# Attention outputs merged on VectorE and GpSimd instead of transposed on TensorE, and hops issued on ScalarE's queue

**Profile.** The page is one execution under the profiler, slowest core; times in us unless marked ns, Lnnn a source line. Parts: engine busy times, 40 slices in busy tenths (PEclk is TensorE's granted clock), DMA queues, the critical chain, the costliest instruction groups (busy, mean ns, idle before and its releaser), DMA issues.

```text
span 227.1 us, 5646 instructions; the slowest of 8 cores (222.7 to 227.1 us)
## 1 busy us (share of the span) xinstructions
PE 212.0 (93%) x2170; PEld 162.3 (71%) x2170; DVE 153.4 (68%) x400; ACT 134.7 (59%) x211; POOL 137.4 (60%) x145
## 2 busy tenths in 40 slices
PE   7998969967999899999799999999999989999994
PEld 5887667747878667977687787778776677776663
DVE  4453737671477988768775798687899887573181
ACT  2220742261386556796578767967868895955611
POOL 0001894881979598997699398929867707207040
PEclk9999979995899999999999999999999999999999
DMA  6969799779975921299784121030010000010011
GB/s 90 111 167 142 107 126 133 129 154 104 116 192 72 148 52 50 57 114 149 95 140 96 50 59 34 30 85 0 3 49 25 3 25 16 0 38 0 4 36 36
DMA packets 16765, 17.25 MB, mean 76 GB/s; under 512 B 1620, under 2 KB 14536, under 8 KB 16738
## 3 DMA queue, kind: packets, MB, share of 16 engines
q1 hardware_dynamic: 16738, 16.89, 44.3%
HBM read 8.48 MB, written 1.61 MB: 44 GB/s over the span
## 4 chain that ended last, share of the span: by engine, by line
PE 59%; DMA 12%; POOL 9%; DVE 8%; issue 4%; SPq 4%; ACT 2%; POOLq 0%; DVEq 0%
PE ln L752 11%; PE pv L869 9%; PE st L847 7%; DMA x_pack<-x_stage 5%; PE sa L817 4%; DMA pixels_beside<-in_x 4%; PE st L852 3%; PE ffn L922 3%; DMA qkv_sb<-in_qkv_weights 3%; PE ffn L904 3%; PE qkv L933 3%; PE pv L882 3%; POOL x_stage L322 2%; PE qkv L800 2%; SPq L277 2%
## 5 line engine op out<-in xcount | busy, mean ns | idle before, releaser
L612 DVE TENSOR_REDUCE row_max<-sa 100x4 fp32r<-100x788 f32 (+1 forms) x64 | 62.4, 975 | 22.5 <-PE sa L817 22.3
L484 ACT ACTIVATE probs<-st 100x792 f32<-100x792 f32 (+1 forms) x64 | 53.1, 830 | 27.8 <-PE st L852 26.4
L336 POOL TENSOR_TENSOR rstd<-var,neg_half 100x4 f32<-100x4 f32 (+1 forms) x19 | 17.5, 921 | 53.6 <-DVE var L574 53.4
L752 PE MATMUL ln<-wtok_sb,x_pack 126*100 126x128 f32 x280 | 39.1, 296 | 6.3 <-DMA x_pack<-x_stage 6.3
L752 PEld LDWEIGHTS ln<-wtok_sb,x_pack 126*100 126x100 f32 x280 | 35.4, 183 | 8.9 <-DMA x_pack<-x_stage 5.0
L322 POOL COPY x_stage<-pixels 84x980 f32<-84x980 f32 (+1 forms) x18 | 31.5, 1772 | 5.9 <-DMA x_pack<-x_stage 5.9
L847 PE MATMUL st<-q_hl,k_hi 32*100 32x198 f32 (+1 forms) x256 | 33.3, 290 | 0.3 <-ACT probs L484 0.2
L847 PEld LDWEIGHTS st<-q_hl,k_hi 32*100 32x100 f32 (+1 forms) x256 | 20.9, 158 | 15.0 <-issue 8.4
L852 PE MATMUL st<-q_max,k_lo 32*100 32x198 f32 (+1 forms) x256 | 28.3, 250 | 0.0
L817 PE MATMUL sa<-k_hi,q_hl 32*100 32x198 f32 (+1 forms) x256 | 27.2, 289 | 0.9 <-DVE row_max L612 0.9
L869 PE MATMUL pv<-probs,v 97*32 97x198 f32 (+1 forms) x512 | 25.7, 334 | 0.1
(11 more groups left out here) (99 smaller groups left out, 366.7 us busy)
## 6 DMA issues: line engine op xcount, KB each, us to landing
pixels<-in_x SPq DMA_DIRECT2D x42, 150.1 KB
x_pack<-x_stage SPq DMA_DIRECT2D x26, 162.4 KB
x_pack<-x_stage SPq DMA_DIRECT2D x14, 129.9 KB
pixels_beside<-in_x SPq DMA_DIRECT2D x6, 150.1 KB
out<-out_sb SPq DMA_DIRECT2D x7, 100.0 KB
out<-out_sb SPq DMA_DIRECT2D x7, 96.0 KB
x_pack<-probs SPq DMA_DIRECT2D x2, 162.4 KB
wtok_sb<-in_wtok SPq DMA_DIRECT2D x1, 315.0 KB
```

The costliest lines, as they stand in the source:

```text
L336: nc.gpsimd.tensor_tensor(rstd[i][:, at], var[i][:, at], neg_half[:, at], ALU.pow)\
L484: nc.scalar.activation(probs[m][0:KEYS[kt], kt, 2 * jp:2 * jp + 2, :], both_banks(ST, KEYS[kt]), ACT.Exp, scale=DK ** -0.5).then_inc(exp_r ...
L612: nc.vector.reduce_max(row_max[m][0:rows, qt, 64 * jp:64 * jp + 64].rearrange("p (j c) -> p j c", j=2)[:, :, DK:DK + G], both_banks(SA, ro ...
L752: last = mm(psum[0:rows, c:c + D], x_pack[n % 2][0:k, m, t, t0:t0 + rows], wtok_sb[0:k, t, :], start=t == 0, stop=t == STEPS - 1)
```

**Timings so far.**

| | before |
|---|---|
| median of 3 runs | 229.13 us (228.14 to 231.39) |
| the profiled execution | 228.9 us, its slowest core's span 227.1 us |
| TensorE busy | 212.0 us (93%) |
| VectorE busy | 153.4 us (68%) |
| ScalarE busy | 134.7 us (59%) |
| GpSimd busy | 137.4 us (60%) |
| granted TensorE clock, mean of the core | 0.977 |
| chain that ended last, largest shares | PE 59%, DMA 12%, POOL 9%, DVE 8% |

**Computes.**

```python
def tok(img, W, b, token, pos):            # img (B, 3, 196, 196)
    patches = img.reshape(Bn, C, 14, 14, 14, 14).transpose(0, 2, 4, 1, 3, 5).reshape(Bn, 196, 588)
    tokens = einsum('bsd,hd->bsh', patches, W) + b
    return concatenate([cls, tokens], axis=1) + pos
def attn(latent, ...):
    Q, K, V = [einsum('bnd,hdk->bhnk', latent, w) + bias[None, :, None, :] for ...]
    P = softmax(einsum('bhqk,bhmk->bhqm', Q, K) / 16 ** 0.5, axis=-1)
    out = einsum('bhqm,bhmk->bhqk', P, V)
    return transpose(out, (0, 2, 3, 1)).reshape(b, n, d) @ out_w.T
def ffn(x, W1, b1, W2, b2):
    h = gelu(x @ tril(W1).T + b1)
    return h @ tril(W2).T + b2
h = tok(x, ...)
h = h + attn(layernorm(h), ...)
h = h + ffn(layernorm(h), ...)
```

**Change tried.**

- The hops of pairs 2 to 7 are issued by ScalarE, between its computations, and no longer by SyncE. SyncE's list now has only loads, early hops and stores.
- `weigh_v` takes, for the second group, columns of v shifted by 16, so that its heads stand on the upper 16 of each 32 partitions and the sums on the lower 16. ScalarE copies PV times a mask of the lower halves (`keep_low`); VectorE adds PV with its two groups exchanged, times a mask of the upper halves (`merge`). The first half of `merged` then holds all outputs, the second half all sums, each on the other 16 partitions of its 32; a shuffle brings the sums to their outputs and a reciprocal follows (`swap`). GpSimd multiplies (`divide`), and ScalarE adds the bias from SBUF (`keep_attn`). The rows of the projection's weights are reordered on the host to match.
- `turn_output` and `turn_back` are gone. `transpose_max` and `weigh_v`, which reuse PV, wait for the merge and no longer for `keep_attn`.
- All five lists have new orders. TensorE's has 139 filling products (before: 128); behind `weigh_v(0, 0, 1)` there are 58 (before: 43).

```diff
-        o_sb = sb("o_sb", [128, G * W])
-        inv = sb("inv", [100, 2, G, Q4])
-        o_tok = sb("o_tok", [100, 2, D])
+        low_half = sb("low_half", [128, G, W])
+        merged = sb("merged", [128, G, W])
+        sums = sb("sums", [128, W])
+        inverse = sb("inverse", [128, W])
+        weighted = sb("weighted", [128, W])
...
+        swap_halves = [(r + DK) % 32 for r in range(32)]
+
+        def outputs():
+
+            return PV[:, 0:G * W].rearrange("p (g t) -> p g t", g=G)
...
-            def hop(n, s):
-
-                sp.wait_ge(packed, SHIFTS * (n - 2) + s + 1)
-                upto(sp, tok_done, ln_count(n - 1))
-                for m in range(2):
-                    sp.dma_start(x_pack[n % 2][ROWS * s:ROWS * (s + 1), m, 0:steps(s), :],
-                                 x_stage[rows_of(m), s, 0:steps(s), :]).then_inc(hops_in[n % 2], 16)
-
...
-            load(0, 0); load(0, 1); load_embedding(); hop_early(0, 0); load_place(); load_tokens(); hop_early(0, 1)
-            load(1, 0); load_qkv(); load(1, 1); hop_early(1, 0); load(2, 0); load(2, 1); hop_early(1, 1); load(3, 0)
-            hop(2, 0); hop(2, 1); hop(2, 2); load(3, 1); load(4, 0); load(4, 1); hop(3, 0); hop(3, 1); hop(3, 2)
-            load_ffn(); load(5, 0); hop(4, 0); load(5, 1); hop(4, 1); hop(4, 2); hop(5, 0); load(6, 0); load(6, 1)
-            hop(5, 1); hop(5, 2); load(7, 0); hop(6, 0); load(7, 1); store(0); hop(6, 1); hop(6, 2); hop(7, 0)
-            hop(7, 1); hop(7, 2); store(1); store(3); store(2); store(4); store(5); store(6); store(7, 0); store(7, 1)
+            load(0, 0); load(0, 1); load_place(); load_tokens(); hop_early(0, 0); load_embedding(); hop_early(0, 1)
+            load(1, 0); load_qkv(); load(1, 1); hop_early(1, 0); load(2, 0); hop_early(1, 1); load(2, 1); load(3, 0)
+            load(3, 1); load(4, 0); load_ffn(); load(4, 1); load(5, 0); load(5, 1); load(6, 0); load(6, 1); load(7, 0)
+            load(7, 1); store(1); store(0); store(3); store(2); store(5); store(4); store(6); store(7, 0); store(7, 1)
 
...
+            def divide(n, m):
+
+                image = 2 * n + m
+                pool.wait_ge(merged_ready, image + 1)
+                pool.wait_ge(inverse_ready, image + 1)
+                upto(pool, attn_ready, image)
+                nc.gpsimd.tensor_tensor(weighted[:, :], merged[:, 0, :], inverse[:, :], ALU.mult).then_inc(weighted_ready, 1)
+
...
+            inverse_deviation(0, 2); normalise(0, 2); divide(0, 0); pack(4, 0); pack(4, 1); pack(4, 2); q_split(2, 0)
+            divide(0, 1); k_split(2, 0); low_part_of_k(1, 1, 1); q_split(2, 1); low_part_of_k(2, 0)
+            inverse_deviation(0, 3); normalise(0, 3); pack(5, 0); k_split(2, 1); inverse_deviation(1, 0)
...
+            def hop(n, s):
+
+                act.wait_ge(packed, SHIFTS * (n - 2) + s + 1)
+                upto(act, tok_done, ln_count(n - 1))
+                for m in range(2):
+                    nc.scalar.dma_start(x_pack[n % 2][ROWS * s:ROWS * (s + 1), m, 0:steps(s), :],
+                                 x_stage[rows_of(m), s, 0:steps(s), :]).then_inc(hops_in[n % 2], 16)
 
...
-            def copy_o(n, m):
+            def keep_low(n, m):
 
                 act.wait_ge(pv_done, 2 * n + m + 1)
-                upto(act, turn_done, 2 * n + m)
-                nc.scalar.activation(o_sb[:, :], PV[:, 0:G * W], ACT.Copy).then_inc(o_ready, 1)
+                if n == 0 and m == 0:
+                    act.wait_ge(tokens_in, 16)
+                upto(act, merged_ready, 2 * n + m)
+                nc.scalar.activation(low_half[:, :, :], outputs(), ACT.Copy, scale=mask_lo).then_inc(low_half_ready, 1)
 
             def keep_attn(n, m):
 
-                act.wait_ge(unturn_done, 2 * n + m + 1)
+                act.wait_ge(weighted_ready, 2 * n + m + 1)
                 upto(act, oproj_done, n)
-                nc.scalar.activation(attn[:, m, :], PV[:, 0:W], ACT.Identity, bias=vb_c).then_inc(attn_ready, 1)
+                nc.scalar.activation(attn[:, m, :], weighted[:, :], ACT.Identity, bias=vb_c).then_inc(attn_ready, 1)
 
...
+            pack_early(0, 0, 2); pack_early(0, 1, 2); pack_early(1, 0, 2); keep_xhat(0, 0); keep_q(0, 0); keep_k(0, 0)
+            k_high(0, 0, 0); q_high(0, 0, 0); q_high(0, 1, 0); keep_xhat(0, 1); k_high(0, 1, 0); keep_q(0, 1)
+            pack_early(1, 1, 2); keep_k(0, 1); v_out(0); k_high(0, 0, 1); q_high(0, 0, 1); k_high(0, 1, 1)
+            q_high(0, 1, 1); keep_xhat(1, 0); exp(0, 0, 0); keep_k(1, 0); k_high(1, 0, 0); exp(0, 0, 1); hop(2, 0)
+            keep_q(1, 0); q_high(1, 0, 0); keep_xhat(1, 1); exp(0, 0, 2); keep_q(1, 1); hop(2, 1); k_high(1, 1, 0)
+            keep_k(1, 1); q_high(1, 1, 0); hop(2, 2); exp(0, 0, 3); q_high(1, 0, 1); exp(0, 1, 0); k_high(1, 0, 1)
+            keep_low(0, 0); exp(0, 1, 1); v_out(1); k_high(1, 1, 1); q_high(1, 1, 1); hop(3, 0); exp(0, 1, 2)
+            hop(3, 1); hop(3, 2); exp(0, 1, 3); keep_low(0, 1); exp(1, 0, 0); keep_xhat(2); exp(1, 0, 1); keep_k(2)
+            keep_q(2); keep_attn(0, 0); hop(4, 0); hop(4, 1); q_high(2, 0); hop(4, 2); k_high(2, 0); keep_attn(0, 1)
...
-            def divide(n, m):
-
-                dve.wait_ge(turn_done, 2 * n + m + 1)
-                turned = PV[0:100, :].rearrange("p (t g j r) -> p t g j r", t=2, g=G, j=Q4)
-                nc.vector.reciprocal(inv[:, :, :, :], turned[:, :, :, :, DK]).then_inc(inv_ready, 1)
-                dve.wait_ge(inv_ready, 2 * n + m + 1)
-                nc.vector.tensor_tensor(
-                    o_tok[:, :, :].rearrange("p t (h d) -> p (t h) d", d=DK),
-                    PV[0:100, :].rearrange("p (a r) -> p a r", r=32)[:, :, 0:DK],
-                    inv[:, :, :, :].rearrange("p t g j -> p (t g j)").unsqueeze(2).to_broadcast([100, 16, DK]),
-                    ALU.mult).then_inc(o_tok_ready, 1)
+            def merge(n, m):
+
+                image = 2 * n + m
+                dve.wait_ge(low_half_ready, image + 1)
+                dve.wait_ge(pv_done, image + 1)
+                upto(dve, weighted_ready, image)
+                upto(dve, sums_ready, image)
+                nc.vector.scalar_tensor_tensor(out=merged[:, :, :], in0=outputs()[:, ::-1, :], scalar=mask_hi,
+                                               in1=low_half[:, :, :], op0=ALU.mult, op1=ALU.add).then_inc(merged_ready, 1)
+
+            def swap(n, m):
+
+                image = 2 * n + m
+                dve.wait_ge(merged_ready, image + 1)
+                upto(dve, inverse_ready, image)
+                nc.vector.stream_shuffle(sums[:, :], merged[:, 1, :], swap_halves).then_inc(sums_ready, 1)
+                dve.wait_ge(sums_ready, image + 1)
+                upto(dve, weighted_ready, image)
+                nc.vector.reciprocal(inverse[:, :], sums[:, :]).then_inc(inverse_ready, 1)
 
...
+            maximum(1, 0, 2); merge(0, 0); spread_q(1, 1, 1); swap(0, 0); mask_ffn_weights(); maximum(1, 0, 3)
+            place(2); statistics(0, 2); add_max(1, 0); maximum(1, 1, 0); maximum(1, 1, 1); maximum(1, 1, 2)
+            merge(0, 1); spread_q(2, 0); spread_k(2, 0); spread_k(2, 1); spread_q(2, 1); swap(0, 1); maximum(1, 1, 3)
+            place(3); statistics(0, 3); add_max(1, 1); maximum(2, 0, 0); residual(0); maximum(2, 0, 1)
...
                 image = 2 * n + m
                 pe.wait_ge(max_ready, 4 * image + 4)
-                upto(pe, attn_ready, image - 1)
+                upto(pe, merged_ready, image - 1)
                 upto(pe, q_max_ready, image)
                 for qt, (t0, rows) in enumerate(TILE):
...
                 if g == 0:
                     pe.wait_ge(exp_ready, 4 * image + 4)
                     pe.wait_ge(v_ready, n + 1)
-                    upto(pe, attn_ready, image)
+                    upto(pe, merged_ready, image)
                     if image + 1 < B:
                         pe.wait_ge(q_max_ready, image + 2)
                 for kt in range(2):
+                    heads = v[n % NQ][0:KEYS[kt], m, kt, :, :].rearrange("p h c -> p (h c)")
                     for j in range(Q4):
-                        last = mm(PV[32 * j:32 * j + 32, g * W:(g + 1) * W],
-                                  v[n % NQ][0:KEYS[kt], m, kt, 4 * g + j, :],
+                        c = 32 * (4 * g + j) - DK * g
+                        last = mm(PV[32 * j:32 * j + 32, g * W:(g + 1) * W], heads[:, c:c + 32],
                                   probs[m][0:KEYS[kt], kt, j, g * W:(g + 1) * W],
                                   start=kt == 0, stop=kt == 1)
                 if g == 1:
                     last.then_inc(pv_done, 1)
-
-            def turn_output(n, m):
-
-                pe.wait_ge(o_ready, 2 * n + m + 1)
-                for g in range(G):
-                    for tt, (t0, rows) in enumerate(LAP):
-                        c = (G * tt + g) * 128
-                        last = mm(PV[0:rows, c:c + 128], o_sb[:, g * W + t0:g * W + t0 + rows], ident_sb[:, :],
```

(105 more changed lines are left out.)

167 lines of the change are left out of this document (54 added, 113 removed).

**Forecast.** Behind the first 60 us TensorE was taken to bound the kernel: 13.3 us of transposes saved less 6.5 us of added fills leaves 6.8 us, so 222.3 us; with 0.7 us for waits 223 us, 80% between 217.5 and 230.

**Effect.** New time over old: 1.160, so slower.

The changed kernel takes 268.2 us (median of 4, 266.3 to 270.5) against 229.7 us before (median of 4, 228.1 to 231.4): it is 38.5 us slower. The ratio is 1.160, 95% interval 1.144 to 1.176; it compares only executions in the faster of the chip's two states, and so is not the quotient of the two medians. The profiled execution took 270.5 us; its slowest core has a span of 268.7 us, the other seven 253.1 to 266.4 us, where before all eight lay between 222.7 and 227.1 us. The granted clock of TensorE differs with them: 0.826 in the mean of the slowest core, 0.844 to 0.913 in the others, against 0.962 to 0.985 before.

A forecast was written before the change was run, and what follows sets the result against it.

The forecast's parts named there:

- TensorE bounds the kernel and loses 13.3 us of transposes, less 6.5 us of added filling products: TensorE's list over 16 images: two transpose steps per image leave, 15 filling products come, leaving 6.8 us won.
- a shuffle and a longer reciprocal of some 0.3 us each by estimate, so 0.55 us more: VectorE's division per image: with a merge of 0.62 us, less 0.42 + 0.25 us lost, 9 us more in all.
- I take 0.7 us for waits: Whole kernel: allowance for waits, added to 222.3 us to give 223 us.
- mostly before 150 us, where it has slack: ScalarE's issue of 18 hops: 13.5 us more if each costs 0.75 us, falling mostly where ScalarE has room.
- way to the other side: ScalarE's hops: late exponentials, late hop of pair 2, 13.5 us reaching TensorE, giving 236 us; any slower result had 0.13.
- stays about as long: Last image's chain: length about unchanged, its two TensorE steps being replaced by a shuffle and a GpSimd product.
- GpSimd's 16 products: GpSimd's list: it gets 16 products, named among what other engines take on, with no time of their own.

**Why the prediction was wrong.**

The changed kernel took 268.2 us instead of 229.7 us. The main cause of these 38.5 us is VectorE's reciprocal on 128x198 sums, and most of its price was paid in the last four images, where TensorE's clock fell to half: with a copy in its place, and nothing else changed, the kernel took 247.7 instead of 268.2 us, and one such reciprocal per image, added to the kernel before, took that from 231.2 to 265.2 us. The second cause, nearly as large, is that the hops wait in ScalarE's list: with the hops back in SyncE's list and the feed-forward weights loaded right behind those of pair 2, the kernel took 249.5 us. With both, so without the division, it took 233.3 us, 2.4 us above the kernel before on the same chip.

- **TensorE bounds the kernel and loses 13.3 us of transposes, less 6.5 us of added filling products.** The list did get shorter, but the time did not. Even with reciprocal and late hops both out of the way, 233.3 us stand against 230.9 us before, not 6.8 us under it. From image 5 to image 11 that kernel needs 65.2 us in the mean of the cores (67.7 us on the slowest), the kernel before 63.8 us (64.1), with VectorE busy for 18.50 of 20 us between 160 and 180 us (before: 17.57). TensorE is busy for 212.6 us in it against 212.0 before, at a mean clock of 0.948 against 0.977, so part of what the shorter list won went into a lower clock. That the other engines now set the pace fits these numbers, but no run separates it from the new orders; it stays open where exactly the 13.3 us went.
- **The failed step: "a shuffle and a longer reciprocal of some 0.3 us each by estimate, so 0.55 us more".** The merge came out as priced, 0.623 us, and the shuffle near it, 0.376 us. The reciprocal took 1.392 us, over four times the estimate. The row that it was scaled from had 16 elements per partition and took 0.252 us; the new one has 198. The difference, 1.140 us over 182 elements, is 6.3 ns per element by estimate; a copy of the same 128x198 took 0.281 us in the median, so it is the operation and not the size. VectorE got 27.5 us instead of 9. That is 1.7 us per image, or, at the 10.6 us per image of the kernel before, an estimated 3.2 us in 20, where the prediction had 1.1 and VectorE had 2.4 us left. The Trainium skill, "VectorE: DVE Perf Modes", section "First, the fixed hardware budget", says that the reciprocal is an iterated divide with a repeat count of 8; the trace agrees in that it took five times a copy's duration.
- **"I take 0.7 us for waits" had no term for the clock.** A kernel in which TensorE is the tight engine at full clock is not safe from an engine beside it: in the changed kernel TensorE was down to 18.51 of 20 us between 160 and 180 us, and then had clock 0.81 and 0.50 (1.2 GHz) in the next two stretches of its slowest core. With the hops on SyncE, the reciprocal cost 2.0 us up to image 11 in the mean of the cores (5.8 us on the slowest) and 11.8 us more (12.1) in the next four images, for part of them at half clock. At half clock TensorE was busy for all of the 20 us between 200 and 220 us. The Trainium skill, "TensorE: Matmul & The Clock Gate", section "A second HAM failure mode: psum-queue depth-cycling", tells of a kernel in which short pauses between groups of matmuls make the clock swing between its two levels. The trace agrees in that pauses of TensorE precede the fall: on the slowest core it was busy for 4.60 and 4.65 of 5 us between 185 and 195 us, with one wait of 0.70 us for VectorE's maximum. But the kernel before has the same wait of 0.70 us at 183 us, in a stretch of 4.30 of 5 us, and keeps the full clock. So which pauses cost the clock in the changed kernel is not shown; that the reciprocal brings the fall about is, by the copy in its place.
- **The hops: "mostly before 150 us, where it has slack".** The prediction looked at how long ScalarE would be occupied and found room. The 0.75 us per issue held (0.77 us), but they are the price of one transfer and not of the two of a hop: ScalarE issued 36 transfers, 27.6 us and not 13.5 us. Where four of them stood in a row, at 73.7 us, the next exponential waited 2.50 us for them. What counted more is when a hop's turn came. SyncE had issued the six transfers of pair 2 between 41.5 and 46.5 us; ScalarE issued them between 48.5 and 58.5 us, as its list puts exponentials and copies between them that wait for a TensorE at half clock. The embedding of pair 2 began at 66.4 instead of 52.4 us. The prediction's way to the other side named late exponentials and a late hop of pair 2, with 236 us; the hops were worth 14.4 us (copy in place) to 18.7 us (real reciprocal), and should have been part of the sum. Moving the hops back also put the loads of later pairs behind them again; whether these loads, free to run ahead, slow the hops' transfers was not tried alone: the last hop of pair 2 landed after 8.6 us against 6.6 us before, that of pair 3 after 10.2 us.
- **The tail: "stays about as long".** It did: 25.1 us from the last transpose of the maxima to the end, before and after.
- **GpSimd's 16 products**, which the prediction put at nothing, took 0.61 us each. The chain holds a few of them; their price was not tried alone.

**What to carry to other kernels.**

Price every operation that is new for an engine by a row with the same operation and the same elements per partition, or take its slope; a reciprocal is not a copy. When work leaves the tight engine for a neighbour that is itself at 88%, ask first whether TensorE will still be fed without pauses: here the lost clock cost more than the delay of the work itself. A transfer that others wait for belongs in a list that waits for nothing else, and when lists are exchanged singly, what the other lists expect of their order has to be looked up: with the weights' load left in its old place VectorE stood for 17 us, and the kernel took 243.3 instead of 233.3 us.
